# Eight like blocks to a step, head groups of four, and operand rows spread by DMA

## The diff under test

A step is now eight blocks, and each block has the same kinds of work for several batches, each piece at a fixed lag in blocks behind the load of x. The heads are worked in two groups of four. One transpose of 128 columns of x serves four heads; its high and low parts are copied out once for a group, and DMAs spread the rows to the four heads' stacks, which are now rings of three groups. G is made for a group with three products, and a small product makes the row that the key bias needs. The exponentials go key tile by key tile through a ring of three quarters. PSUM has two banks each for `ps_st`, `ps_s` and `ps_f`, one for the values and one, `ps_m`, shared by all small products. The diff, cut:

```diff
+BLOCKS = 8
+RING = 3
+LAG_TX = 0
+LAG_G = 1
+LAG_MAX = 3
+LAG_NEG = 7
+LAG_EXP = 8
+LAG_PV = 9
+LAG_SUM = 13
+LAG_SUMT = 14
+LAG_PROJ = 15
+LAG_BIAS = 17
+LAG_RESID = 20
+LAG_NORM = 21
+LAG_X1T = 22
+LAG_FFN = 24
+LAG_LO = 25
+LAG_STAT2 = 32
+LAG_NORM2 = 33
+LAG_STORE = 34
+class Batch:
...
-        x_b = sb("x_b", [P, T, DIM])
-        x_split = sb("x_split", [P, T, H, P])
-        k_stack = sb("k_stack", [P, H, SEQ], F32R)
-        g_stack = sb("g_stack", [P, H, SEQ], F32R)
+        probs = sb("probs", [P, RING, GH, SEQ])
+        k_stack = sb("k_stack", [P, RING * GH, SEQ], F32R)
+        g_stack = sb("g_stack", [P, RING * GH, SEQ], F32R)
+        ps_st, ps_s, ps_f, ps_pv, ps_m = psum("ps_st", 2), psum("ps_s", 2), psum("ps_f", 2), psum("ps_pv", 1), psum("ps_m", 1)
...
+            def spread_k(b, g):
+                sp.wait_ge(xlo_done, b.u(g) + 1)
+                sp.sem_inc(sp_seen, 1)
+                wait(sp, st_ready, (b.u(g) - 2) * (GH * T))
+                for j in range(GH):
+                    of = slice(j * BLK, (j + 1) * BLK)
+                    for i, src in enumerate((xt_hi, xt_hi, xt_lo)):
+                        sp.dma_start(k_stack[i * BLK:(i + 1) * BLK, slot_of(b, g, j), :].bitcast(F32),
+                                     src[of, :].bitcast(F32)).then_inc(k_in[g][j], 16)
+            def spread_g(b, g):
+                sp.wait_ge(glo_done, b.u(g) + 1)
+                for j in range(GH):
+                    of = slice(j * BLK, (j + 1) * BLK)
+                    for i, src in enumerate((gt_hi, gt_lo, gt_hi)):
+                        sp.dma_start(g_stack[i * BLK:(i + 1) * BLK, slot_of(b, g, j), :].bitcast(F32),
+                                     src[of, :].bitcast(F32)).then_inc(g_in[g][j], 16)
+            def spread_c(b, g):
+                sp.wait_ge(c_done, b.u(g) + 1)
+                for j in range(GH):
+                    sp.dma_start(g_stack[CROW:NROW, slot_of(b, g, j), :].bitcast(F32),
+                                 c_rows[:].bitcast(F32)).then_inc(g_in[g][j], 16)
+            def spread_neg(b, g):
+                sp.wait_ge(neglo_done, b.u(g) + 1)
+                for j in range(GH):
+                    for i, src in enumerate((neg_hi, neg_lo)):
+                        sp.dma_start(g_stack[NROW + i * GH:NROW + (i + 1) * GH, slot_of(b, g, j), :].bitcast(F32),
+                                     src[:].bitcast(F32)).then_inc(neg_in[g][j], 16)
...
-            def split_x(a):
-
-                pool.wait_ge(xa_loaded, a.n * 16 + 16)
-
-                wait(pool, kt_ready, a.n * H)
-                pool.sem_inc(split_begun, 1)
-                xv = x_a[:].rearrange("p t (h d) -> p (t h) d", d=DH)
-                parts = x_split[:].rearrange("p t h c -> p (t h) c")
-                nc.gpsimd.tensor_scalar(parts[:, :, 0:DH].bitcast(F32R), xv, 1.0, 1.0,
-                                        ALU.mult, ALU.mult).then_inc(hi_split, 1)
-                nc.gpsimd.tensor_scalar(parts[:, :, DH:2 * DH].bitcast(F32R), xv, 1.0, 1.0, ALU.mult, ALU.mult)
-                pool.wait_ge(hi_split, a.n + 1)
-                nc.gpsimd.tensor_tensor(parts[:, :, 2 * DH:3 * DH].bitcast(F32R), xv, parts[:, :, 0:DH],
-                                        ALU.subtract).then_inc(split_done, 1)
...
+            def add_tiles(b, g, k, pair):
+                u = b.u(g)
+                pool.wait_ge(exp_done, u * (GH * T) + k * GH + 2 * pair + 2)
+                heads = slice(2 * pair, 2 * pair + 2)
+                here = (2 * b.r + g) * 4 + k
+                total = tile_sum[:, heads, :]
+                if k == 1:
+                    wait(pool, sum_ready, u)
+                    nc.gpsimd.tensor_tensor(total, probs[:, (here - 1) % RING, heads, :], probs[:, here % RING, heads, :],
+                                            ALU.add).then_inc(add_done, 1)
+                else:
+                    pool.wait_ge(add_done, u * (2 * (T - 1)) + 2 * (k - 2) + pair + 1)
+                    nc.gpsimd.tensor_tensor(total, total, probs[:, here % RING, heads, :],
+                                            ALU.add).then_inc(add_done, 1)
...
+            def transpose_x(s, i):
+                b, g = at(s, i, LAG_TX), i // 4
+                if not b:
+                    return
+                pe.wait_ge(xa_loaded, b.n * 16 + 16)
+                for j in range(GH):
+                    wait(pe, k_in[1 - g][j], 48 * b.n + (48 if g else 0))
+                misc_free(s, i, "x")
+                for t in range(T):
+                    last = nc.tensor.transpose(ps_m[:, 0, t * P:(t + 1) * P], x_a[:, t, g * P:(g + 1) * P], ident[:])
+                last.then_inc(xt_ready, 1)
+            def make_g(s, i):
+                b, g = at(s, i, LAG_G), i // 4
+                if not b:
+                    return
+                if isinstance(b.n, int) and b.n == 0 and g == 0:
+                    pe.wait_ge(prep_w, 1)
+                for j in range(GH):
+                    wait(pe, g_in[1 - g][j], 64 * b.n + (64 if g else 0))
+                misc_free(s, i, "g")
+                mm(ps_m[:, 0, :], wg_hi[:, g, :], xt_hi[:], start=True, stop=False)
+                mm(ps_m[:, 0, :], wg_lo[:, g, :], xt_hi[:], start=False, stop=False)
+                mm(ps_m[:, 0, :], wg_hi[:, g, :], xt_lo[:], start=False, stop=True).then_inc(g_ready, 1)
+            def make_c(s, i):
+                b, g = at(s, i, LAG_G), i // 4
+                if not b:
+                    return
+                misc_free(s, i, "c")
+                mm(ps_m[0:2 * GH, 0, :], wc_both[:, g, :], xt_hi[:], start=True, stop=False)
+                mm(ps_m[0:2 * GH, 0, :], wc_hi[:, g, :], xt_lo[:], start=False, stop=True).then_inc(c_ready, 1)
+            def key_scores(s, i, j):
+                b = at(s, i, LAG_EXP)
+                if not b:
+                    return
+                g, k = i // 4, i % 4
+                if k == 0:
+                    pe.wait_ge(neg_in[g][j], 32 * b.n + 32)
+                wait(pe, exp_done, b.u(g) * (GH * T) + k * GH + j - 1)
+                slot = slot_of(b, g, j)
+                mm(ps_st[:, j % 2, :], k_stack[0:ROWS, slot, k * P:(k + 1) * P], g_stack[0:ROWS, slot, :],
+                   start=True, stop=True).then_inc(st_ready, 1)
+            def blocks(s, general):
+                for i in range(BLOCKS):
+                    key_scores(s, i, 0)
+                    scores(s, i, 0)
+                    if i % 4 == 3:
+                        transpose_max(s, i)
+                    half_ffn(s, i, 0, general)
+                    key_scores(s, i, 1)
+                    scores(s, i, 1)
+                    if i % 4 == 0:
+                        transpose_x(s, i)
+                    if i % 4 == 1:
+                        make_g(s, i)
+                    if i == 6:
+                        transpose_x1(s, i, 0)
+                    if i == 7:
+                        transpose_x1(s, i, 1)
+                    key_scores(s, i, 2)
+                    scores(s, i, 2)
+                    values(s, i)
+                    if i % 4 == 1:
+                        prob_sums(s, i)
+                    key_scores(s, i, 3)
+                    scores(s, i, 3)
+                    half_ffn(s, i, 1, general)
+                    if i % 4 == 1:
+                        make_c(s, i)
+                    if i % 4 == 2:
+                        transpose_sums(s, i)
+                    if i % 4 == 3:
+                        project(s, i)
+                    number = s.c * BLOCKS + i
+                    if s.trip is None and 1 <= number <= PREP_BANKS:
+                        transpose_weights(number - 1)
+                    if s.trip is None and number == PREP_BANKS + 4:
+                        sum_low_weights()
...
+            def high_x(s, i):
+                if b := at(s, i, LAG_TX):
+                    act.wait_ge(xt_ready, b.u(i // 4) + 1)
+                    nc.scalar.copy(xt_hi[:], ps_m[:, 0, :]).then_inc(xhi_done, 1)
+            def exps(s, i, j):
+                b = at(s, i, LAG_EXP)
+                if not b:
+                    return
+                g, k = i // 4, i % 4
+                u = b.u(g)
+                here = (2 * b.r + g) * 4 + k
+                act.wait_ge(st_ready, u * (GH * T) + k * GH + j + 1)
+                if j == 0:
+                    wait(act, pv_done, u * T + k - 2)
+                if j % 2 == 0:
+                    wait(act, add_done, u * (2 * (T - 1)) + (2 * k - 2 * (T - 1) if k < 3 else 0) + j // 2 + 1)
+                nc.scalar.activation(probs[:, here % RING, j, :], ps_st[:, j % 2, :], ACT.Exp).then_inc(exp_done, 1)
...
```

More of the change, by code:

```diff
@@ L247, in build, with slot_of @@
         GU_BANKS = 2 * KD * HT // BANK_BLOCKS
-        ATT_LOADS = 13
+        ATT_LOADS = 8
+        PREP_MEMSETS = 6
         block = ctx.enter_context(nc.Block())
[L252 to L256, removed]
+        def slot_of(b, g, j):
+            return b.ring(g) * GH + j
         @block.sync
```

(181 more changed lines are left out.)

1016 lines of the change are left out of this document (453 added, 563 removed).

## What the kernel has to compute

```python
q, k, v = (einsum('bshr,hdr->bshd', einsum('bshd,hrd->bshr', xh, V), U) + b for U, V, b in ...)
scores = jnp.einsum('bqhd,bkhd->bhqk', q, k) / DH ** 0.5
attn = jax.nn.softmax(scores, axis=-1)
x = _layernorm(x + jnp.einsum('bhqk,bkhd->bqhd', attn, v).reshape(b_, s_, d))
gate = jnp.einsum('bsd,hd->bsh', x, wg)   # wg, wu, wd: int32 weights / 127, hidden size 768
up = jnp.einsum('bsd,hd->bsh', x, wu)
x = _layernorm(x + jnp.einsum('bsh,dh->bsd', jax.nn.silu(gate) * up, wd))
```

## Baseline

| | |
|---|---|
| time, median of 3 (lowest to highest) | 2047.28 us (2047.05 to 2047.58) |
| profiled execution | 2040.37 us, span 2038.4 us |
| busy: TensorE, VectorE, ScalarE, GpSimd | 1855.1, 1476.7, 1365.0, 1557.1 us |
| chain of waits: TensorE, VectorE, issue, ScalarE, GpSimd | 60%, 17%, 10%, 8%, 4% |
| mean granted TensorE clock | 0.971 |
| landing of a load of 32 KB (Vk, median of 4) | 2.1 us |

### One profiled run, no edit

The page is one execution under the profiler, slowest core; times in us unless marked ns, Lnnn a source line. Parts: engine busy times, 40 slices in busy tenths (PEclk is TensorE's granted clock), DMA queues, the critical chain, the costliest instruction groups (busy, mean ns, idle before and its releaser), DMA issues.

```text
span 2038.4 us, 34973 instructions
## 1 busy us (share of the span) xinstructions
PE 1855.1 (91%) x10136; PEld 1196.4 (59%) x10136; DVE 1476.7 (72%) x2545; ACT 1365.0 (67%) x2474; POOL 1557.1 (76%) x1350
## 2 busy tenths in 40 slices
PE   6789999999999999999999999999999999999976
PEld 4446655566655566655566665556665556665645
DVE  6767677777778777778777778777778777777724
ACT  2667666676666677666677666667666767666653
POOL 0676877877878877877877887887787887787783
PEclk9889999999999999999999999999999999999998
DMA  2000000000000000000000000000000000000000
GB/s 77 21 22 22 32 32 22 21 31 21 31 32 21 22 30 21 32 31 21 31 21 32 21 32 31 21 21 31 21 31 31 21 21 32 21 32 21 10 21 21
DMA packets 19443, 54.16 MB, mean 27 GB/s; under 512 B 5136, under 2 KB 6800, under 8 KB 19344
## 3 DMA queue, kind: packets, MB, share of 16 engines
q1 hardware_dynamic: 19344, 53.19, 7.4%
HBM read 36.41 MB, written 16.78 MB: 26 GB/s over the span
## 4 chain that ended last, share of the span: by engine, by line
PE 60%; DVE 17%; issue 10%; ACT 8%; POOL 4%; DVEq 0%; SPq 0%; ACTq 0%; DMA 0%; POOLq 0%
PE ps_s L489 10%; PE ps_o L521 9%; DVE row_max L922 9%; PE ps_s L597 9%; PE ps_st L503 8%; PE ps_st L597 6%; PE ps_o L617 6%; POOL hid_lo L360 3%; ACT probs L741 3%; DVE g_stack L915 3%; PE ps_o L551 3%; ACT x L764 2%; PE ps_m L469 2%; PE ps_o L530 2%; PE ps_m L477 2%
## 5 line engine op out<-in xcount | busy, mean ns | idle before, releaser
L922 DVE TENSOR_REDUCE row_max<-ps_s 128x1 f32<-128x512 f32 x1024 | 659.2, 686 | 95.6 <-PE ps_s L489 85.9
L741 ACT ACTIVATE probs<-ps_st 128x512 f32<-128x512 f32 x1024 | 572.0, 605 | 206.9 <-PE ps_st L503 204.5
L354 POOL TENSOR_TENSOR tile_sum<-tile_sum,probs 128x512 f32<-128x512 f32 x512 | 655.8, 1281 | 46.4
L503 PE MATMUL ps_st<-g_stack,k_stack 128*128 128x512 f32 x1024 | 441.9, 454 | 75.2 <-ACT probs L741 69.4
L489 PE MATMUL ps_s<-k_stack,g_stack 128*128 128x512 f32 x1024 | 430.1, 440 | 21.5 <-DVE row_max L922 14.3
L360 POOL TENSOR_TENSOR hid_lo<-hid,hid_hi 128x512 fp32r<-128x512 f32 x192 | 265.8, 1384 | 182.7 <-ACT hid_hi L779 182.7
L503 PEld LDWEIGHTS ps_st<-g_stack,k_stack 128*128 128x128 f32 x1024 | 194.8, 195 | 271.1 <-ACT probs L741 245.6
L350 POOL TENSOR_TENSOR tile_sum<-probs 128x512 f32<-128x512 f32 x256 | 328.1, 1282 | 18.8 <-ACT probs L741 18.7
L915 DVE SCALAR_TENSOR_TENSOR g_stack<-ps_m,a,g_stack 32x512 fp32r<-32x512 f32 x256 | 190.4, 744 | 168.3 <-ACT g_stack L728 161.0
L489 PEld LDWEIGHTS ps_s<-k_stack,g_stack 128*128 128x128 f32 x1024 | 190.0, 189 | 202.4 <-DVE row_max L922 161.4
L521 PE MATMUL ps_o<-probs,x_b 128*32 128x512 f32 x2048 | 273.0, 606 | 4.6 <-DVE x L996 3.0
(11 more groups left out here) (103 smaller groups left out, 2410.6 us busy)
## 6 DMA issues: line engine op xcount, KB each, us to landing
x_a<-in_L_attn_x SPq DMA_DIRECT2D x32, 512.0 KB, 3.2
x_b<-in_L_attn_x SPq DMA_DIRECT2D x32, 512.0 KB, 3.2
out_x<-x SPq DMA_DIRECT2D x32, 512.0 KB, 2.6
raw_gate<-in_L_ffn_w_gate SPq DMA_DIRECT2D x1, 768.0 KB, 7.0
raw_up<-in_L_ffn_w_up SPq DMA_DIRECT2D x1, 768.0 KB, 8.8
raw_down<-in_L_ffn_w_down SPq DMA_DIRECT2D x1, 768.0 KB, 11.8
vk<-in_L_attn_Vk SPq DMA_DIRECT2D x4, 32.0 KB, 2.1
bv_rows<-in_L_attn_bv SPq DMA_DIRECT2D x1, 128.0 KB, 5.2
```

The lines of the kernel that those rows point to most:

```text
L354: last = nc.gpsimd.tensor_tensor(total, total, probs[:, h, k, :], ALU.add)
L503: mm(ps_st[:, i % 2, :], k_stack[:, h, k * P:(k + 1) * P], g_stack[:, h, :], start=True, stop=True).then_inc(st_ready, 1)
L741: nc.scalar.activation(probs[:, h, k, :], ps_st[:, i % 2, :], ACT.Exp).then_inc(exp_done, 1)
L922: v.tensor_reduce(row_max[:, q, h:h + 1], ps_s[:, i % 2, :], AX.X, ALU.max).then_inc(max_done, 1)
```

## A guess before measuring

The prediction took TensorE to bound the kernel, at 54 us a batch or 6.75 us a block. Some 240 full blocks are 1,620 us, and filling and draining about 200, giving 1,820 us, range 1,730 to 1,940.

## Timing with the edit

Slower: a run takes 2.2% more time than it did.

| | time, us | before in the same runs | ratio, 95% interval |
|---|---|---|---|
| changed kernel | 2093.46 (2087.43 to 2094.88) | 2047.16 | 1.0222 (1.0201 to 1.0244) |

The change made the kernel 2.2% slower, 46 us. The profiled execution took 2092.65 us, with a span of 2090.9 us and a mean granted clock of 0.958 (before 2038.4 us and 0.971).

A forecast was written before the change was run, and what follows sets the result against it.

The forecast's parts named there:

- the change removes 3.6 us of its work a batch and adds 1.5: TensorE, per batch: dropping 24 of 32 transposes of x saves 3.6 us; transposing maxima and sums twice, plus row product, adds 1.5.
- About 52 us of TensorE are left a batch: TensorE's busy time per batch after the work removed and added, from 54.03 us busy in a 58 us stretch.
- Idle time falls from some 4 us to 2: TensorE's idle time: mixed work in every block lets maxima and exponentials run beside other matmuls, giving 54 us a batch.
- An issue takes 0.45 us and the next begins 0.49 after it: DMA queue: 72 small DMAs a batch take 35 us of a step of about 54, so they fit.
- Filling and draining the longer pipeline: Start and end of the run: about 200 us, added to some 240 full blocks of 1,620 us.
- The other side: Strongest case against: maxima's DMAs or the single shared PSUM bank delay TensorE every block, 7.7 us, 2,050 us; slower, chance 0.09.

## Looking back

### Why the prediction was wrong

The forecast was 1,820 us, faster, with a range of 1,730 to 1,940 us; the kernel took 2093.46 us against 2047.16, so it lies outside and on the other side. The main cause of the measured outcome is that TensorE's idle time grew by 126 us, from 183 to 309, while its busy time fell by 73. About 83 of the 126 lie in the middle of the run, where it was idle 6.8 us a batch in place of 4.2. Above all it stood in one wait of 2.5 us a batch (0.2 before) for the low half of the sixth hidden tile, which ScalarE rounds and GpSimd then subtracts, and a clock near half followed. With that tile rounded earlier by ScalarE and split earlier by GpSimd, and nothing else changed, the kernel took 2030.4 us, ratio 0.9934 to the kernel before instead of 1.0222: shortening this one wait from 2.5 to 1.0 us gave back 59 us, the clock's part included, more than the 46 that were lost. The rest of the growth is at the ends: filling and draining, the part of the span outside 32 batches of the middle's length, took 35 us longer than before. With the rows spread by a quarter as many DMAs of the same bytes (those of three heads of four left out) the kernel took 2052.78 us, that part went back from 128.3 to 92.2 us, and the middle stayed at 61.4 us a batch.

- *TensorE bounds the kernel, and the change removes 3.6 us of its work a batch and adds 1.5.* Right: 2.1 us less by this sum, and 2.0 less in the middle (56.6 to 54.6).
- *About 52 us of TensorE are left a batch.* Wrong in its base. The 54.03 us were of a window of 58 us that was taken for a whole step, and the batch was put at 59.1 us from a count of 65 maxima in 120 us. Marks 16 batches apart give 60.78 us, with 56.6 busy; after, 54.6 were left. With the tile early the same work took 53.1 at a mean clock of 1.00 in place of 0.97.
- *Idle time falls from some 4 us to 2, as maxima and exponentials run beside other matmuls, so a batch takes 54 us.* This is the step that failed: idle time was 6.8 us, and a batch took 61.33. Of the 7.3 us too few, about 2.6 are the base above and 4.8 idle time. The overlap came in part: in 600 us TensorE's waits for exponentials and maxima fell from 33.4 to 21.7. What the step left out is the order in the lists. Like blocks even out the totals, but they put dependent work into neighbouring places of several in-order lists. The hidden tile of one block is needed by the next block's product, and two norm passes, an exponential and two additions stood ahead of it. A second case is the 2 us of second-norm passes at the end of a block, which hold back the next block's first exponential, 1.4 us a batch. Totals of 35 to 44 us a batch on the other engines say nothing of that.
- *An issue takes 0.45 us and the next begins 0.49 after it, so 72 of them are 35 us and fit, and the rows of K and G have over a block until use.* Mis-sized: 0.59 and 0.63 between tiles, about 45 us a batch. They just fit in the middle: the first scores waited at most 1.3 us for their rows, 4.4 in 600, and with 9 issues a group in place of 36 the period stayed. The forecast missed that 24 of them in a row, 15.5 us, and a landing of 2.0 stand between the copy of x and the first scores of a group, which is what the filling pays.
- *Filling and draining the longer pipeline takes about 200 us beside 240 full blocks.* Too low. With 240 blocks at the measured 7.67 us, 1,840 us, the rest of the span is 251. So of the 271 us between the forecast and the span, 220 lie in the block and 51 in the ends. While it fills there is little work to hide the 24 issues of a group, and TensorE was busy 156.5 us of the first 240, against 199.9 before.
- *The other side: the maxima's DMAs or the single shared PSUM bank hold TensorE up in every block, 7.7 us a block and 2,050 us.* The size of a block was right by luck, as the cause was not this. The landing of negated maxima has no row among TensorE's waits in the middle, and waits through the shared bank (for the low half of G ahead of the sums) are under 0.9 us a batch.

The clock is a price that no step had. Behind the 2.5 us wait the granted clock was 0.62 and 0.53 of full speed for 4 us, the lower of the two levels for most of it, and eight value products took 1.82 us in place of 1.06. Shortening the wait to 1.0 us took more from TensorE's busy time (1.5 us a batch) than from its idle time (0.7). The Trainium skill, TensorE: Matmul & The Clock Gate, section What's actually happening, says that an idle array is gated to 1.2 GHz and a busy one runs at 2.4; the trace agrees, with a granted clock of 1.00 ahead of the wait and 0.53 behind it.

The chain of waits misled the first explanation. It put 18% of the span on SyncE's queue, and merging those issues left the period as it was, since TensorE's own list came to the first scores at most 1.3 us ahead of the rows. The chain is not harmless for good: with the tile early, the waits for those rows grew from 4.4 to 10.3 us in 600. The Trainium skill, DMA: Bandwidth & Descriptors, section Issuing engines are not separate DMA queues, calls the time to initiate a DMA usually small beside the DMA. For one DMA the trace agrees (0.59 us against a landing of 2.0), but in a row of 24 the issues were 15.5 us against one landing.

What stays open: the other waits of the middle (for maxima 0.5 us at a time, for the exponentials, at what looks like the loop's end) were not taken apart one by one, so that 54 us a batch could be reached isn't shown. The lowest measured was 57.90 us, with the tile early, the second norm split over two blocks and the DMAs merged (rows of three heads of four left out), in 1951.8 us.

### What to carry to other kernels

When work is cut into like blocks, follow each tile that one block makes and the next one needs through the in-order lists of every engine on its way, and put it ahead of what nobody waits for; the balance of the totals doesn't do this. Take the period from marks many steps apart, not from one window. A chain of waits names one of several chains that may end together, so test it by removing it; and merge small DMAs only where the first reader needs all that the merged one brings.

### What the runs showed that was not expected

- One DMA of 64 KB that writes eight partitions landed in 3.2 to 4.3 us, where the first of four of 16 KB landed 2.0 us after its issue began, and one of 64 KB that writes 32 partitions in 2.0 us too. With the row products of four heads merged into one DMA in this way, and the negated maxima alike, the kernel took 2163.33 us against 2093.46.
- The issue of a DMA between tiles took 0.59 us against 0.45 for the small loads from memory, whether it moved 64 KB or 8 KB (0.58).
- Every third batch was longer, by 2 to 5 us. In the kernel with merged DMAs TensorE stands 2.31 us ahead of the first product of a block with nothing that it waited for in the profile, and the clock is at half behind it:

```profile
1010.00:1012.00 2.00, 1.05 (x3) 0.90 (x4) 0.00 (x0) 0.22 (x1) 0.00 (x0) 0.78 0.04 12
1012.00:1014.00 2.00, 2.00 (x7) 1.51 (x6) 0.69 (x1) 0.54 (x2) 0.00 (x0) 0.50 0.03 8
```

The loop's body is three batches, so its end is the likely place; no run tested it.
